# Eight half-tile buffers for the output projection's partial sums, in the place of input tokens that are no longer read

## The edit

The O jobs get eight buffers of their own, `oh`, in tokens 1024 to 2047 of the eight blocks of XNT, viewed as float32. Their first eight loads are issued once the job `Q 59`, the last that reads those tokens, has ended, and after all F stores have landed. Behind the store of half r comes the load of half r + 5, which waits until the store of half r - 3 has landed. The F jobs keep the three buffers xh. The count of jobs, matmuls, adds and bytes is the same, as is the plan of the fillers.

```diff
+NOH = 8
...
@@ -128,6 +129,11 @@
         for v in range(1, 4):
             assert step_of[self.where[("V", v, 15)]] < 16 * NST * v - 2
 
+    def free_to(self, g):
+
+        return 1 + max(self.fil_ord[self.where[kind]]
+                       for kind in (("Q", g), ("V", 3, 15), ("K", 7, 7), ("F", 63)))
+
@@ -201,6 +207,10 @@
     def xh(r):
         return XH[:, (r % 3) * 512:(r % 3 + 1) * 512]
 
+    def oh(r):
+        j = r % NOH
+        return XNT[:, j * T + 1024:j * T + 2048].bitcast(F32)
+
 
     CM, SM, MM = SL[:, 2 * 4096:4 * 4096], SL[:, 4 * 4096:6 * 4096], SL[:, 6 * 4096:8 * 4096]
     GR, GN = KB, SL[:, 0:8192]
@@ -529,10 +541,14 @@
                         "p (r k c) -> p k r c", r=2, k=32)[:, 2 * tt:2 * tt + 2]
                     op = v.tensor_tensor(dst, b.rearrange("p (k r c) -> p k r c", k=2, r=2),
                                          BVB.rearrange("p (k r c) -> p k r c", k=2, r=2), ALU.add)
-                else:
-                    r = kind[1] + (64 if kind[0] == "O" else 0)
+                elif kind[0] == "F":
+                    r = kind[1]
                     v.wait_ge(s_hl[r % 3], (r // 3 + 1) * 16)
                     op = v.tensor_tensor(xh(r), b, xh(r), ALU.add)
+                else:
+                    r = kind[1]
+                    v.wait_ge(s_ol[r % NOH], (r // NOH + 1) * 16)
+                    op = v.tensor_tensor(oh(r), b, oh(r), ALU.add)
                 op.then_inc(s_con2, 1)
 
             v.wait_ge(s_con, 6 * 16)
@@ -588,23 +604,35 @@
             def rows(d, r):
                 return d[(r // 2) * 128:(r // 2 + 1) * 128, (r % 2) * 512:(r % 2 + 1) * 512]
 
-            def load(r):
-                src = rows(x_d, r) if r < 64 else part_d[r - 64]
+            def load_x(r):
                 if r >= 3:
                     sp.wait_ge(s_hs[r % 3], (r // 3) * 16)
-                sp.dma_start(out=xh(r), in_=src).then_inc(s_hl[r % 3], 16)
-
-            load(0)
-            load(1)
-            for r in range(128):
-                if r + 2 < 128:
-                    load(r + 2)
-                dst = part_d[r] if r < 64 else rows(out_d, r - 64)
-                kind = ("F", r) if r < 64 else ("O", r - 64)
-                sp.wait_ge(s_con2, plan.con_ord[plan.where[kind]] + 1)
-                sp.dma_start(out=dst, in_=xh(r)).then_inc(s_hs[r % 3], 16)
+                sp.dma_start(out=xh(r), in_=rows(x_d, r)).then_inc(s_hl[r % 3], 16)
+
+            def load_part(r):
+                if r >= NOH:
+                    sp.wait_ge(s_os[r % NOH], (r // NOH) * 16)
+                sp.dma_start(out=oh(r), in_=part_d[r]).then_inc(s_ol[r % NOH], 16)
+
+            load_x(0)
+            load_x(1)
+            for r in range(64):
+                if r + 2 < 64:
+                    load_x(r + 2)
+                sp.wait_ge(s_con2, plan.con_ord[plan.where[("F", r)]] + 1)
+                sp.dma_start(out=part_d[r], in_=xh(r)).then_inc(s_hs[r % 3], 16)
             for b in range(3):
-                sp.wait_ge(s_hs[b], len(range(b, 128, 3)) * 16)
+                sp.wait_ge(s_hs[b], len(range(b, 64, 3)) * 16)
+            sp.wait_ge(s_fil, plan.free_to(59))
+            for r in range(NOH):
+                load_part(r)
+            for r in range(64):
+                sp.wait_ge(s_con2, plan.con_ord[plan.where[("O", r)]] + 1)
+                sp.dma_start(out=rows(out_d, r), in_=oh(r)).then_inc(s_os[r % NOH], 16)
+                if r >= 3 and r - 3 + NOH < 64:
+                    load_part(r - 3 + NOH)
+            for b in range(NOH):
+                sp.wait_ge(s_os[b], len(range(b, 64, NOH)) * 16)
 
         @blk.gpsimd
         def _(gp):
@@ -665,7 +693,7 @@
                     load_wq(p + 1)
                 if p in (1, 3):
                     load_wv((p + 3) // 2)
-            gp.wait_ge(s_fil, max(fil(("Q", 57)), fil(("V", 3, 15)), fil(("K", 7, 7)), fil(("F", 63))))
+            gp.wait_ge(s_fil, plan.free_to(57))
             gp.dma_start(out=XNT.rearrange("p (j t) -> p j t", j=8)[:, :, 0:1024],
                          in_=wo_d).then_inc(s_wo, 16)
     return nc
```

More of the change, by code:

```diff
@@ L231, in build_nc @@
         s_hs = [sem(f"half_out{i}") for i in range(3)]
+        s_ol = [sem(f"part_in{i}") for i in range(NOH)]
+        s_os = [sem(f"out_out{i}") for i in range(NOH)]
         s_ms = sem("memsets")
```

## The computation

```python
# x: (8, 4096, 1024) float32, 16 heads of 64
xn = _layernorm(x)
q, k, v = xn @ Wq.T + bq, xn @ Wk.T + bk, xn @ Wv.T + bv      # split into heads
attn = softmax(einsum('bhqd,bhkd->bhqk', q, k) / 8)
attention = einsum('bhqk,bhkd->bhqd', attn, v)                # heads joined: (B, S, 1024)
ffn = real(ifft(fft(xn) @ w)) + bias                          # w complex, 1024 x 1024
out = x + (attention @ Wo.T + bo) + ffn
```

## Where the time went without the edit

| | |
|---|---|
| time, median of 3 runs | 2585.72 us (2583.74 to 2587.76) |
| the profiled execution's own time | 2585.61 us |
| its span (slowest core) | 2583.9 us |
| spans of the eight cores | 2574.4 to 2583.9 us |
| busy: TensorE / ScalarE / VectorE | 87% / 77% / 63% |
| chain that ended last | PE 72%, ACT 9%, DVE 8%, issue 5%, DMA 4% |
| DMA over the whole span | 103.83 MB, 40 GB/s on average |
| last exponential ends | about 2476 us after the span's start |

### One profiled run, no edit

How to read it: one execution, slowest core, us unless ns; L and a number is a source line. 1 busy time by engine, 2 the same in 40 slices (tenths; PEclk the granted TensorE clock), 3 DMA queues, 4 the chain that set the end, 5 groups by cost and what they waited for, 6 DMA issues and landing times.

```text
span 2583.9 us, 39777 instructions; the slowest of 8 cores (2574.4 to 2583.9 us)
## 1 busy us (share of the span) xinstructions
PE 2251.6 (87%) x12608; PEld 700.1 (27%) x12608; DVE 1625.6 (63%) x1714; ACT 1978.5 (77%) x2153; POOL 27.7 (1%) x55
## 2 busy tenths in 40 slices
PE   5999989998989999998999999889777777899975
PEld 2445322222222223222222222222222222222221
DVE  3743666666666666666666666666666666777741
ACT  2420888898888889888888888888888888999830
POOL 1000000000000000000000000000000000000000
PEclk9999988999999999999999999989999999999998
DMA  8620100020111000111101111000000000122234
GB/s 214 163 56 1 15 1 1 18 59 33 34 42 49 25 1 1 19 38 38 42 33 50 33 42 33 9 1 1 5 1 1 1 1 5 38 78 78 94 115 138
DMA packets 49528, 103.83 MB, mean 40 GB/s; under 512 B 5488, under 2 KB 6544, under 8 KB 49072
## 3 DMA queue, kind: packets, MB, share of 16 engines
q1 hardware_dynamic: 41472, 83.90, 10.2%
q0 software_dynamic: 7568, 13.20, 3.3%
q10 hardware_dynamic: 288, 4.19, 0.5%
HBM read 80.84 MB, written 33.55 MB: 44 GB/s over the span
## 4 chain that ended last, share of the span: by engine, by line
PE 72%; ACT 9%; DVE 8%; issue 5%; DMA 4%; SPq 0%; DVEq 0%; POOL 0%; ACTq 0%; POOLq 0%
PE pS L376 22%; PE pO L391 19%; ACT pbuf L472 9%; PE pF L320 5%; PE pF L327 5%; PE pF L343 5%; PE pF L334 5%; DMA out<-xh 3%; PE pF L353 3%; DVE psum_p L565 2%; DVE psum_p L569 2%; PE pS L303 1%; PE pS L305 1%; PE pS L287 1%; PE pS L290 1%
## 5 line engine op out<-in xcount | busy, mean ns | idle before, releaser
L472 ACT ACTIVATE pbuf<-pS 128x1024 f16<-128x1024 f32 x2048 | 1922.6, 1060 | 391.3 <-PE pS L378 385.7
L569 DVE TENSOR_TENSOR psum_p<-psum_p,pbuf 128x2048 f16<-128x2048 f16 x896 | 1097.8, 1225 | 572.4 <-ACT pbuf L472 558.9
L376 PE MATMUL pS<-qbuf,kbuf 64*128 64x512 f16 x2048 | 815.8, 398 | 71.2 <-ACT pbuf L472 70.6
L378 PE MATMUL pS<-qbuf,kbuf 64*128 64x512 f16 x2048 | 823.1, 402 | 0.0
L393 PE MATMUL pO<-pbuf,slots 128*64 128x512 f16 x2048 | 668.5, 410 | 0.0
L391 PE MATMUL pO<-pbuf,slots 128*64 128x512 f16 x2048 | 668.3, 410 | 0.0
L376 PEld LDWEIGHTS pS<-qbuf,kbuf 64*128 64x128 f16 x2048 | 190.2, 93 | 931.1 <-issue 931.1
L327 PE MATMUL pF<-xnt,wqb 128*128 128x512 f16 x512 | 169.4, 428 | 97.3 <-DVE xh L535 52.7
L320 PE MATMUL pF<-xnt,wkb 128*128 128x512 f16 x512 | 163.8, 415 | 71.1 <-DVE qbuf L525 70.0
L391 PEld LDWEIGHTS pO<-pbuf,slots 128*64 128x64 f16 x2048 | 144.0, 110 | 248.3 <-issue 248.3
L378 PEld LDWEIGHTS pS<-qbuf,kbuf 64*128 64x128 f16 x2048 | 190.5, 93 | 0.0
(11 more groups left out here) (65 smaller groups left out, 1038.7 us busy)
## 6 DMA issues: line engine op xcount, KB each, us to landing
xh<-x SPq DMA_DIRECT2D x64, 256.0 KB, 2.7
part_scr<-xh SPq DMA_DIRECT2D x64, 256.0 KB, 2.0
xh<-part_scr SPq DMA_DIRECT2D x64, 256.0 KB, 2.8
out<-xh SPq DMA_DIRECT2D x64, 256.0 KB, 2.5
slots<-x SPq DMA_DIRECT2D x16, 512.0 KB, 5.7
psum_p<-x SPq DMA_DIRECT2D x16, 512.0 KB, 4.5
slots<-cmat ACTq DMA_DIRECT2D x1, 2048.0 KB, 13.3
slots<-smat ACTq DMA_DIRECT2D x1, 2048.0 KB, 23.8
```

The costliest lines, as they stand in the source:

```text
L376: te.matmul(b[:, 0:512], k[0:64, kc * 128:(kc + 1) * 128], q[0:64, :], start=True, stop=True)
L378: te.matmul(b[:, 512:1024], k[64:128, kc * 128:(kc + 1) * 128], q[64:128, :], start=True, stop=True, tile_position=(64, 0)).then_inc(s_sc, 1)
L472: sc.activation(pbuf(s)[:, (u % 2) * 1024:(u % 2 + 1) * 1024], ps[u % 2], AF.Exp, bias=-LN64, scale=0.125).then_inc(s_ex, 1)
L569: v.tensor_tensor(psb(g), psb(g), pbuf(s), ALU.add).then_inc(s_add, 1)
```

## Timing with the edit

Change in run time: -1.7%.

The changed kernel takes 2541.5 us (median of the undisturbed executions, 2540.6 to 2545.1 us) against 2586 us before. The ratio is 0.983, 95% interval 0.981 to 0.985, so some 44 us are gone.

What follows compares the result with a forecast made beforehand. The prediction took the output-projection tail to be bound by a ring of three buffers; 27 jobs going from 3.7 to 2.1 us save 43 us, so 2586 - 43 = 2543 us, range 2533 to 2561.

Steps and rivals of the forecast that it cites:

- the stretch that was named: Tail after attention: some 28 leftover half-tile output-projection jobs run alone, one every 3.65 us, and the change acts there.
- Where the time goes: Tail after attention: roughly 27 jobs go from 3.7 to 2.1 us each, saving 43 us.
- a ring of three buffers: store, landing, reload, add: Output-projection tail: this ring, not TensorE or VectorE, was said to set the pace of one job every 3.65 us.
- A reload is issued five jobs ahead: Tail with eight buffers: the store a reload waits for is three jobs old, so the ring's latency leaves the path.
- The new pace of 2.1 us: Tail after the change: 2.1 us a job, taken from TensorE's about 1.8 us or transfers' 1.8 to 2.5 us.
- its own sum: Tail saving: 27 x (3.7 - 2.1) = 43 us, taken off 2586 us to give 2543 us.
- The other side: Tail: memory gives only 131 GB/s or landings lengthen in proportion; pace stays 3.7 us, time 2587 us; within 0.2% given 0.03.
- During attention nothing changed: Attention phase: no change; the first eight loads have several microseconds before the first add.

## Afterwards

### Why the prediction was right in its time and partly wrong in its reason

The measured 2541.5 us lies by the forecast of 2543 us, and the stretch that was named is the one that changed. What made the old kernel slow there was, for 30 of the 44 us, the order in which SyncE issues its transfers, and not the number of buffers. The reasons one by one:

**Where the time goes: right.** The forecast said that only the tail, some 28 half-tile jobs that run alone behind the attention, would change. On the slowest core the tail went from 103.3 to 62.4 us, and its pace from about 3.7 to 2.1 us a job.

**What bound the tail: the wrong step.** The forecast said "a ring of three buffers: store, landing, reload, add". The numbers already spoke against it: landing 3.3 us, reload 2.9, add 0.7 and issues 0.7 make a lap of at most 7.6 us (both landings are counted from the issue, so the issues are in them already), which over three buffers is 2.5 us a job or less, not 3.7. The main cause of the measured gain is the order of issue in SyncE's queue. In the kernel before, the load of half r + 2 waits for the landing of store r - 1 and stands ahead of store r, which was long ready; SyncE waited 74.7 us of the tail there, and a job cost a store's landing, counted from its issue, and the issue of the load, 3.3 + 0.4 us. With the three old buffers kept in their place and only the store put ahead of the load, the kernel took 2553.9 us, 30 us of the 44. With eight buffers and the load kept ahead of the store it took 2568.3 us, and stores still went out one by one every 3.7 us; its gain came from the last load being issued five jobs earlier, which spared SyncE five waits for a landing, 17.3 us. The three buffers moved to the new place in the old order changed nothing (ratio 1.0003, 0.9992 to 1.0014). What held the ready store up is the pair, a load ahead of it and that load's wait for the newest store. No run kept the load ahead and let it wait for an older store, so whether that alone would have done is not shown.

**"A reload is issued five jobs ahead": right, and it is the second cause.** With the store first and the load two jobs ahead, the time was 2553.1 to 2556.4 us whether there were three, four or eight buffers: add, store, load and landing, 4.0 to 5.6 us, make two jobs. Three jobs ahead gave 2545.5 us, five 2541.5 us; the tails of the cores at full clock were 67 to 71 us with eight buffers and two jobs ahead, 56 to 62 with six buffers and three, 54 with eight and five. Buffers count only as far as this look-ahead needs them.

**The new pace of 2.1 us: right on the slowest core, in part by luck.** It was taken as a middle between 1.8 us of TensorE and 1.8 to 2.5 us of transfers. The slowest core ran its matmuls without a gap at 2.10 us a job, because its granted clock was 0.81; neighbours at 1.00 did a job in 38 us / (178/8) = 1.71 us and had a tail of 54 us instead of 62 us. The transfers were not the limit, though close: at 298 GB/s the engines' share was 0.96. The forecast had no lower clock in it. With 1.7 us its own sum, 27 jobs times the difference to 3.7 us, would have said 54 us instead of 43; of the 45 us by which the two profiled spans differ, 41 are the slowest core's shorter tail and 4 its earlier arrival at it.

**The other side did not come.** The forecast's rival was that memory gives no more than 131 GB/s with eight cores, or that landings stretch in proportion. The rate went to 250 to 298 GB/s. Landings of the reloads did stretch, from 2.9 to 4.1 us on the slowest core and to 4.4 to 5.8 us on the six at full clock, but five jobs of look-ahead, 10.5 us on the one and 8.6 us on the others, cover that, except for 4.8 us of waits on one core. The Trainium skill, "DMA: Bandwidth & Descriptors", section "Rules for kernel authors", advises to issue a transfer early and wait on its semaphore late; the runs with two, three and five jobs of look-ahead agree (2556.4, 2545.5 and 2541.5 us). Those with the load first add that a load issued early must not hold up a store whose data is ready.

**During attention nothing changed: right.** From 2250 to 2470 us no add waits for a transfer in either trace, and the cores reach the tail at 2472 to 2479 us in both.

### What to carry to other kernels

Where one engine issues both loads and stores in the order of its program, put the store whose data is ready ahead of the load that waits for an older store, and look at the queue's own waits before buying buffers: "the add waits for the load" may mean that the load was issued late. (Issuing the stores from another engine than the loads was not tried.) Then choose the look-ahead so that the way from one add to the add that its load feeds, divided by the jobs ahead, is below the compute pace, with the landing taken as it is at the higher rate (4.0 to 5.8 us here) and not as the slower kernel's profile shows it (2.9 us). When checking a theory of a ring, divide its lap by the number of buffers first: if the measured pace is slower than that, something else is serial.

### What the runs showed of the hardware that was not expected

**The clock within one die.** In the tail of the changed kernel cores 6 and 7 had a granted clock of 0.81 while cores 4 and 5 of the same die had 1.00 (2495 to 2525 us); start to start of two matmuls was some 260 ns against 213 ns (38 us over 146 and over 178 matmuls gives 260 and 213). All four cores of the other die were at 1.00 too. The value lies between the two levels of 1.2 GHz (0.50) and 2.4 GHz (1.00). On core 6 the clock was 0.58 on the mean from 2478 to 2482 us, behind a stretch of 4 us in which TensorE was busy for 0.6 us, then 0.98 for 4 us, and 0.81 from 2486 us to the end with TensorE busy throughout; core 5 rose in the same way and stayed at 1.00. In the kernel before the tail has such cores as well, on both dies: from 2490 to 2500 us cores 0, 1, 4 and 5 were at 0.81 and cores 2, 3, 6 and 7 at 1.00. There TensorE had gaps in its work and the tail was as long on either kind (98 to 102 us against 100 to 104). The slower clock cost the slowest core 8 us of tail (62 against 54). Of the kernel's time it cost an estimated 4 us: the slowest of the cores at full clock had a span of 2534.7 us, core 6 one of 2538.7 us.

The Trainium skill, "TensorE: Matmul & The Clock Gate", Part 1, section "Seeing it yourself", tells of a peak-current limit that takes a whole die to 13/16 of the clock, which is 0.8125. This trace agrees with the value and not with the extent: two of the die's four cores stayed at 1.00, with TensorE busy for 30 of 30 us from 2495 to 2525 us on all four. No run here varied what sets it off, so its cause stays open.

**Landings grow with the rate.** The median landing of a reload from 2490 to 2528 us, core by core, was 2.8 to 3.2 us at 130 to 146 GB/s (the kernel before), 3.0 to 3.8 us at 200 to 236 GB/s (the three kernels with the store first and two jobs ahead), 4.2 to 5.1 us at 246 to 287 GB/s (three jobs ahead), and in the changed kernel 4.0 and 4.1 us on the two slower-clocked cores at 250 GB/s, 4.4 to 5.8 us on the six others at 288 to 298 GB/s. The slowest core's 4.1 us is therefore not the landing at the full rate.
